# Four edits to a two-layer graph kernel: the mixer's product beside the second convolution, part of a normalisation on ScalarE, later reads of attention's records, later softmax parts

### Which function is being tuned?

```python
xn = _layernorm(x)
x = x + gnn0(xn) + mix0(xn)          # gnn0: gcn_conv, relu, gcn_conv
x = x + ffn0(_layernorm(x))          # gate: argmax of x @ gate_w + gate_b, 8 experts
xn = _layernorm(x)
x = x + gnn1(xn) + mix1(xn)          # gnn1: gat_conv (4 heads), batchnorm, elu, gat_conv (1 head)
x = x + ffn1(_layernorm(x))

def gcn_conv(x, ...):                # norm = dinv[src] * w * dinv[dst]
    return segment_sum(norm[:, None] * (x @ W)[src], dst) + b

def mix0(x):                         # q, k, v = x @ Wqkv; k and v normalised per head
    return ((q @ (k.T @ v)) / n) @ Wout.T + bout

def gat_conv(x, ...):                # e = leaky_relu(es[src] + ed[dst])
    p = exp(e - segment_max(e)[dst])
    return segment_sum(h[src] * (p / segment_sum(p)[dst]), dst) + b
```

### What does the change do?

There are four parts. (1) The product of `xn` with `k.mix` leaves `stage_mid`: a new side object, `MixProduct`, computes it for one block in each pass of the second convolution, and writes the result over `xn`; `stage_mid` adds it to x for a whole group at once. (2) In `stage_mid` the last step of the layer norm is done on ACT as scale and bias, where DVE did it before. (3) In `stage_gat` the reads of the first two chunks of records are issued behind the store of the fifth group instead of the first. (4) In `stage_gat` three softmax parts on ACT move to later steps, and the small operation that waits for one of them on DVE becomes a part of its own, seven steps later.

```diff
+class MixProduct:
+    def sync(self, sp, s):
+        sp.sem_inc(s.turned, 1)
+        with self.nc.sync.Fori(0, NB) as i:
+            sp.wait_ge(s.turned, i + 1)
+            sp.dma_start(s.staged[:, :], s.xn[:, bass.ds(i, 1), :].rearrange("p a d -> p (a d)")).then_inc(s.stage_ready, 16)
+    def pe(self, pe, s, i, h):
+        first = isinstance(i, int)
+        if h == 0:
+            if not first:
+                pe.wait_ge(s.copied, i)
+            pe.wait_ge(s.stage_ready, 16 * i + 16)
+            for c in range(2):
+                last = self.nc.tensor.transpose(s.pt[:, c * P:(c + 1) * P], s.staged[:, c * P:(c + 1) * P], self.k.ident[:, :])
+            last.then_inc(s.turned, 1)
+            return
+        pe.wait_ge(s.copied, i + 1)
+        if not first:
+            pe.wait_ge(s.kept, i)
+        for c in range(2):
+            last = self.nc.tensor.matmul(s.po[:, 0:D], s.xt[:, c * P:(c + 1) * P], self.k.mix[:, c, :], start=(c == 0), stop=(c == 1))
+        last.then_inc(s.made, 1)
+    def act(self, act, s, i):
+        act.wait_ge(s.turned, i + 2)
+        act.wait_ge(s.made, i + 1)
+        self.nc.scalar.activation(s.xt[:, :], s.pt[:, 0:D], ACT.Copy).then_inc(s.copied, 1)
+    def scale(self, dve, s, i):
+        dve.wait_ge(s.made, i + 2)
+        self.nc.vector.tensor_copy(s.xn[:, bass.ds(i, 1), :], s.po[:, 0:D].unsqueeze(1)).then_inc(s.kept, 1)
...
 stage_mid:
-                    for src, at in ((acc, 0), (rows, 2)) if kind == "row" else ((rows, 0),):
+                    for src, at in ((acc, 0),) if kind == "row" else ((rows, 0),):
...
-                    for at, rhs in ((0, w_sb), (2, k.mix)):
+                    for at, rhs in ((0, w_sb),):
...
+                    nc.vector.tensor_tensor(x, x, xn[:, g * CG:(g + 1) * CG, :], ALU.add).then_inc(v, c.one())
+                    dve.wait_ge(v, c.n)
                     for j in range(CG):
                         b = g * CG + j
                         dve.wait_ge(made, b + 1)
-                        nc.vector.tensor_tensor(x[:, j, :], po[:, b % PO, D:2 * D], x[:, j, :], ALU.add).then_inc(mixed, 1)
-                        dve.wait_ge(mixed, b + 1)
...
+                    if g:
+                        dve.wait_ge(normed, g * CG)
                     group_moments(nc, dve, v, c, stats, mean[:, :], var[:, :], t[:, :])
...
-                    for j in range(CG):
-                        b = g * CG + j
-                        nc.vector.tensor_scalar(xn[:, b, :], acc[:, b, 0:D], mean[:, j:j + 1], rstd[:, j:j + 1],
-                                                ALU.subtract, ALU.mult).then_inc(normed, 1)
+                    nc.vector.scalar_tensor_tensor(out=mean[:, :], in0=mean[:, :], scalar=-1.0, in1=rstd[:, :], op0=ALU.mult, op1=ALU.mult
+                                                   ).then_inc(normable, 1)
...
                         nc.scalar.activation(dev[:, :], var[:, :], ACT.Sqrt).then_inc(rooted, 1)
+                        act.wait_ge(normable, i + 1)
+                        for j in range(CG):
+                            nc.scalar.activation(xn[:, i * CG + j, :], acc[:, i * CG + j, 0:D], ACT.Identity, scale=rstd[:, j:j + 1],
+                                                 bias=mean[:, j:j + 1]).then_inc(normed, 1)
 stage_gat, VectorE:
-                    if c:
-                        dve.wait_ge(kept_done, c)
-                        nc.vector.tensor_scalar(loss[:, c % 2, :], kept_share[:, :], -1.0, None, ALU.add).then_inc(loss_done, 1)
+                def take_loss(c):
+                    dve.wait_ge(kept_done, c)
+                    nc.vector.tensor_scalar(loss[:, c % 2, :], kept_share[:, :], -1.0, None, ALU.add).then_inc(loss_done, 1)
...
-                    for offset, part in ((-18, local_maxima), (-15, across_steps), (-12, shift_scores)):
+                    for offset, part in ((-18, local_maxima), (-15, across_steps), (-12, shift_scores), (-5, take_loss)):
 stage_gat, SyncE:
-                    if g == 0:
-                        bring_first = True
+                    if g == 4:
                         for c in range(2):
                             sp.wait_ge(rec_out[0], 64)
                             sp.dma_start(rec[:, c, :], chunk_rows[c * PP:(c + 1) * PP, :]).then_inc(rec_in[c], 16)
 stage_gat, ScalarE:
-                    for offset, part in ((-11, keep), (-9, exponentiate), (-5, place)):
+                    for offset, part in ((-7, exponentiate), (-6, keep), (-3, place)):
 gps_two_layers:
-                stage_aggregate(nc, k, "conv1", table[1], acc, k.weight)
+                stage_aggregate(nc, k, "conv1", table[1], acc, k.weight, side=MixProduct(xn))
```

More of the change, by code:

```diff
@@ L433, in dve_end, with __init__, open, pe_start @@
                 v.tensor_scalar(self.k.dots[r, g, a * DH0:(a + 1) * DH0], s.dots[r, c:c + DH0], 1.0 / NODES, None, ALU.mult)
+class MixProduct:
+    def __init__(self, xn):
+        self.xn = xn
+    def open(self, nc, k, ctx):
+        self.nc, self.k = nc, k
+        sb, ps, sem = allocators(nc, ctx, "mixrow")
+        self.staged, self.xt = sb("staged", [P, D]), sb("xt", [P, D])
+        self.pt, self.po = ps("pt", [P, 512]), ps("po", [P, 512])
+        self.stage_ready, self.turned, self.copied, self.made, self.kept = (sem(n) for n in ("stage_ready", "turned", "copied", "made", "kept"))
+        return self
+    def sync(self, sp, s):
[3 more added lines that the diff above has]
+            sp.dma_start(s.staged[:, :], s.xn[:, bass.ds(i, 1), :].rearrange("p a d -> p (a d)")).then_inc(s.stage_ready, 16)
+    def pe_start(self, pe, s):
+        pe.sem_inc(s.made, 1)
+    def pe(self, pe, s, i, h):
[14 more added lines that the diff above has]
+        last.then_inc(s.made, 1)
+    def pe_end(self, pe, s):
+        pass
+    def act_start(self, act, s):
+        pass
+    def act(self, act, s, i):
+        act.wait_ge(s.turned, i + 2)
+        act.wait_ge(s.made, i + 1)
+        self.nc.scalar.activation(s.xt[:, :], s.pt[:, 0:D], ACT.Copy).then_inc(s.copied, 1)
+    def act_end(self, act, s):
+        pass
+    def dve_start(self, dve, s):
+        pass
+    def vary(self, dve, s, i):
+        pass
+    def scale(self, dve, s, i):
+        dve.wait_ge(s.made, i + 2)
+        self.nc.vector.tensor_copy(s.xn[:, bass.ds(i, 1), :], s.po[:, 0:D].unsqueeze(1)).then_inc(s.kept, 1)
+    def dve_end(self, dve, s):
+        pass
 RING = 4
@@ L983, in stage_mid @@
         xin = sb("xin", [P, 2, CG, D])
-        xt = sb("xt", [P, XT, 4 * P])
+        xt = sb("xt", [P, XT, 2 * P])
         xg = sb("xg", [P, XT, 2 * P])
@@ L1007, in stage_mid @@
         loaded, x_there, stored, numbered, sent = sem("loaded"), [sem("x_there0"), sem("x_there1")], sem("stored"), sem("numbered"), sem("sent")
-        turned, copied, made, finished, mixed = sem("turned"), sem("copied"), sem("made"), sem("finished"), sem("mixed")
+        turned, copied, made, finished, normable = sem("turned"), sem("copied"), sem("made"), sem("finished"), sem("normable")
         v, rooted, normed = sem("v"), sem("rooted"), sem("normed")
```

### What does the profiler show before the change?

The page is one execution under the profiler, slowest core; times in us unless marked ns, Lnnn a source line. Parts: engine busy times, 40 slices in busy tenths (PEclk is TensorE's granted clock), DMA queues, the critical chain, the costliest instruction groups (busy, mean ns, idle before and its releaser), DMA issues. The chain is left out here.

```text
span 6456.4 us, 81996 instructions
## 1 busy us (share of the span) xinstructions
PE 4490.9 (70%) x16388; PEld 3021.7 (47%) x16389; DVE 3890.2 (60%) x13154; ACT 2355.2 (36%) x8194; POOL 3615.6 (56%) x3642
## 2 busy tenths in 40 slices
PE   6577777555556686997377777775466666678898
PEld 4454555434444475665144444443244444434566
DVE  8655566555555664334577777776577778765110
ACT  3233333200000022222277777774355445533222
POOL 0477777477777722222667777745777777600232
PEclk7788888777777787998677777777677777788899
DMA  3333333333333332333744444423444444332221
GB/s 137 105 111 111 110 111 111 114 103 104 103 104 103 104 101 75 80 81 86 202 108 116 115 115 117 115 71 86 124 124 127 129 128 129 102 128 83 55 34 26
DMA packets 402467, 675.28 MB, mean 105 GB/s; under 512 B 87335, under 2 KB 285331, under 8 KB 400608
## 3 DMA queue, kind: packets, MB, share of 16 engines
q0 software_dynamic: 181552, 458.16, 27.1%
q1 hardware_dynamic: 204656, 205.41, 10.2%
q10 hardware_dynamic: 15936, 8.23, 0.6%
HBM read 557.34 MB, written 108.96 MB: 103 GB/s over the span
## 5 line engine op out<-in xcount | busy, mean ns | idle before, releaser
L1762 POOL DMA_INDIRECT gat_rows<-table,src_idx x1664 | 1653.5, 994 | 594.1 <-issue 448.6
L157 POOL DMA_INDIRECT conv_rows<-table,tile_src x1568 | 1501.3, 957 | 752.1 <-issue 468.5
L1825 PE MATMUL gat_bank<-gat_rows,gat_hot 128*128 128x264 f32 (+1 forms) x3328 | 1311.6, 532 | 559.6 <-DVE acc L1694 382.3
L191 PE MATMUL conv_part<-conv_rows,conv_hot 128*128 x3328 | 1096.6, 498 | 695.0 <-POOLq L150 609.8
L191 PEld LDWEIGHTS conv_part<-conv_rows,conv_hot 128*128 128x128 f32 x3328 | 825.7, 257 | 974.6 <-issue 815.4
L228 DVE TENSOR_TENSOR acc<-acc,conv_part 128x256 f32 x1664 | 701.2, 421 | 845.1 <-PE conv_part L191 720.4
L1825 PEld LDWEIGHTS gat_bank<-gat_rows,gat_hot 128*128 128x128 f32 x3328 | 749.1, 253 | 902.8 <-DVE acc L1694 584.1
L1869 ACT ACTIVATE gat_rows<-gat_rows 128x64 f32<-128x64 f32 (+1 forms) x4160 | 1164.2, 366 | 0.1
L1694 DVE TENSOR_TENSOR acc<-acc,gat_bank 128x264 f32 (+1 forms) x1664 | 702.9, 422 | 379.3 <-PE gat_bank L1825 220.8
L215 DVE TENSOR_SCALAR conv_hot<-iota,lane,weight 128x128 f32<-128x128 f32 x1664 | 448.6, 358 | 8.4 <-PEq L91 8.4
L1228 ACT ACTIVATE mid_xt<-mid_pt 128x512 f32<-128x512 f32 x49 | 29.1, 596 | 1089.3 <-PE mid_pt L1065 1089.2
(11 more groups left out here) (555 smaller groups left out, 6026.1 us busy)
## 6 DMA issues: line engine op xcount, KB each, us to landing
gat_rows<-table,src_idx POOLq DMA_INDIRECT x1664
conv_rows<-table,tile_src POOLq DMA_INDIRECT x1568, 2.8
experts_w<-in_L_ffn_w SPq DMA_DIRECT2D x16, 1024.0 KB, 10.8
table<-acc SPq DMA_DIRECT2D x14, 896.0 KB, 4.1
gat_rec<-record SPq DMA_DIRECT2D x52, 160.2 KB
experts_x<-slots SPq DMA_DIRECT2D x8, 1032.0 KB, 6.3
slots<-prep_zeros SPq DMA_DIRECT2D x8, 1024.0 KB, 17.1
experts_wd<-in_L_ffn_Wd SPq DMA_DIRECT2D x8, 1024.0 KB
```

Of the source, the lines that this page charges most:

```text
L157: nc.gpsimd.indirect_dma_start(out=rows[:, t % RINGT, :], out_offset=None, in_=table, in_offset=bass.IndirectOffsetOnAxis(ap=k.tile_src[:, ...
L191: nc.tensor.matmul(part[j % BANKS][:, 0:D], hot[:, h, j, :], rows[:, bass.ds(slots[j], 1), :].rearrange("p a d -> p (a d)"), start=True, s ...
L1762: nc.gpsimd.indirect_dma_start(out=rows[:, s % SLOTS, :], out_offset=None, in_=table, in_offset=bass.IndirectOffsetOnAxis(ap=k.src_idx[:, ...
L1825: nc.tensor.matmul(bank[s % BANKS][:, 0:ROW], hot[:, s // G % 2, s % G, :], rows[:, s % SLOTS, :], start=True, stop=True).then_inc(multipl ...
```

### How fast was the old version?

| what | us |
|---|---|
| median of 3 runs (lowest, highest) | 6465.92 (6450.89, 6468.62) |
| the profiled execution, its own time | 6458.15 |
| its span in the profile | 6456.4 |
| PE busy | 4490.9 (70%) |
| DVE busy | 3890.2 (60%) |
| POOL busy | 3615.6 (56%) |
| ACT busy | 2355.2 (36%) |

### Did it help?

The kernel now needs 1.5% less time.

| what | before | after |
|---|---|---|
| median (lowest, highest), us | 6465.97 (6450.89, 6468.62) | 6364.68 (6361.83, 6366.72) |
| ratio after to before, 95% interval | | 0.9848 (0.9831 to 0.9865) |
| profiled span, us | 6456.4 | 6365.0 |
| mean granted TensorE clock | 0.794 | 0.820 |
| POOL busy, us | 3615.6 | 3628.5 |

The table puts the 91.4 us in their places. Each length is the difference between two starts in the trace, of the first or last instruction of the kind named; "att. 1" and "att. 2" are the two attention layers.

A forecast was written before the change was run, and what follows sets the result against it. It took TensorE, then VectorE's routing chain, to bound the middle stage, and gathers the second convolution and the attentions' possible gain. Terms: 35 - 2 + 30 + 3 + 6 = 72 us off 6466, giving 6394 us; 6335 to 6445 in 8 of 10 cases.

The forecast's parts named there:

- The first attention, 30 us of at most 60: First attention's steps: later softmax parts let ACT run ahead, winning about half of a 60 us bound from POOL's gather pace.
- The middle stage, 35 us: Middle stage: about 74 us of TensorE work leaves, VectorE's routing chain and ACT round trip then limit; 35 us less.
- The second convolution, 2 us more: Second convolution: paced by gathers, 784 in 1040 us; four more products and one copy per pass fit beside; 2 us added.
- The start of the attentions, 6 us less: Both attention starts: first record reads held the queue 13 us ahead of node loads, mostly hidden; 6 us less for both.
- The second attention, 3 us less: Second attention: gathers already near POOL's own pace, 1.31 us each, so little to win from later softmax parts; 3 us.
- The way to the other side: Exponential delays TensorE about 1 us in 104 chunks, side work slows convolution 40 us; about 6500 us; slower 0.04.

### Why was the prediction right, with two of its terms off?

**The main cause of the outcome.** The measured gain of 101 us (ratio 0.9848) comes mostly from the first attention: its 832 steps went from 1131.0 to 1058.1 us. Of the whole change, the later softmax parts alone, in the kernel before, gave 1058.2 us there and took 75 us off the run (ratio 0.988). With the exponential and the placing alone moved later in the kernel before, the steps took 1079.6 us, 51.4 us less, and with the placing alone put back in the changed kernel 1058.2 us; so the exponential's move brings the larger part, and the kept share's the last 20 us behind it. Moved alone, the kept share brought nothing. ACT, in its instruction order, stands at the exponential until VectorE has got to its part 12 steps ahead of the chunk. With the exponential 9 steps ahead, ACT can be no more than 3 steps in front of VectorE at that point; 7 steps ahead, it can be 5. The kept share has the same kind of wait, for a VectorE part 15 steps ahead. The smaller of the two leads tells the runs apart:

| kept share, exponential (steps ahead) | lead at each | smallest | steps of att. 1, us |
|---|---|---|---|
| -11, -9 (before) | 4, 3 | 3 | 1131.0 |
| -6, -9 | 9, 3 | 3 | 1137.8 |
| -11, -7 | 4, 5 | 4 | 1079.6 |
| -6, -7 (the change) | 9, 5 | 5 | 1058.1 |

The four other kernels with -6 and -7 took 1057.3 to 1058.2 us.

The trace shows what the lead is good for. In one chunk of the kernel before, ACT and TensorE read (start, length, engine and line, and in brackets the idle time before and what ended it):

```profile
3699.97 0.20 ACT L1836 ACTIVATE gat_kept_share<-gat_grown 1x4 f32<-1x4 f32 x1 [4.46 <-DVE gat_grown L1650]
3700.09 2.00 ACT L1869 ACTIVATE gat_rows<-gat_rows 128x64 f32<-128x64 f32 x8
3702.82 0.42 ACT L1840 ACTIVATE gat_pq<-gat_pq 64x256 f32<-64x256 f32 x1 [0.73 <-DVE gat_pq L1663]
```

```profile
3701.28 2.17 PE L1825 MATMUL gat_bank<-gat_rows,gat_hot 128*128 128x264 f32 x4 [0.89 <-ACT gat_rows L1869]
3704.33 1.22 PE L1825 MATMUL gat_bank<-gat_rows,gat_hot 128*128 128x264 f32 x2 [0.88 <-ACT gat_rows L1869]
```

VectorE is in its long softmax part and makes ACT wait 4.46 us, then 0.73 us more. When it is done, TensorE has used up the rows that ACT had scaled and waits twice for the next one, 0.89 and 0.88 us. VectorE, which has its sums to catch up with, then gets its products one by one:

```profile
3707.28 0.43 DVE L1694 TENSOR_TENSOR acc<-acc,gat_bank 128x264 f32 x1 [0.90 <-PE gat_bank L1825]
3708.16 0.43 DVE L1694 TENSOR_TENSOR acc<-acc,gat_bank 128x264 f32 x1 [0.45 <-PE gat_bank L1825]
3709.04 0.43 DVE L1694 TENSOR_TENSOR acc<-acc,gat_bank 128x264 f32 x1 [0.45 <-PE gat_bank L1825]
```

But these products do not wait for ACT. TensorE makes them without a gap, ten records for five products (each product leaves two), and needs 0.88 us for each, as its clock is at the lower of its two levels in this stretch (0.50 of full speed in the window from 3702 to 3710 us):

```profile
3705.89 4.62 PE L1825 MATMUL gat_bank<-gat_rows,gat_hot 128*128 128x264 f32 x10
```

This is so over the whole first attention. VectorE waited 127.6 us for products in the 832 steps before, and 103.7 us of that fell on products that TensorE made without a gap ahead of them at the lower level (the second record of such a product lasts 0.65 us, and 0.39 us at the upper level). With the exponential and the placing moved alone it was 49.2 us in all and 4.4 us of this kind, with the whole change 30.5 and 4.8 us. Of the 49.2 us, 36.7 us fell on products at the upper level for which TensorE itself had waited for a row from ACT; the whole change leaves 12.6 us of those. So the step from a lead of 3 to 4 took away waits for a slow TensorE, and that from 4 to 5 waits for ACT's rows. The lower level itself did not go away, 281 of 832 products for 395, but in the changed kernel hardly any of it falls where VectorE stands and waits.

In the changed kernel ACT waits 4.09 us at the exponential, which is two steps later in its own work than it was, and TensorE has rows left when the wait ends; the eight records of the last line below are four products without a gap:

```profile
3611.62 0.42 ACT L1912 ACTIVATE gat_pq<-gat_pq 64x256 f32<-64x256 f32 x1 [4.09 <-DVE gat_pq L1735]
```

```profile
3610.74 1.53 PE L1897 MATMUL gat_bank<-gat_rows,gat_hot 128*128 128x264 f32 x3
3612.20 0.47 PE L1865 MATMUL gat_x<-ident,gat_pq 64*128 64x64 f32 x2
3612.60 3.31 PE L1897 MATMUL gat_bank<-gat_rows,gat_hot 128*128 128x264 f32 x8
```

The memory page of the Trainium skill, "PSUM — Partial Sum Buffer", section "Engine vs sequencer instructions", says that ScalarE's and VectorE's queues are strict FIFO; the trace agrees, as the scaling of rows, which needs nothing of this chunk's exponential, stands behind it for 4.09 us.

Point by point, against what was forecast:

- *The first attention, 30 us of at most 60.* The direction was right (later parts let ACT run further ahead). The term was mis-sized; it measured 72.9 us, more than the bound. Half of the bound was a guess, and the bound was wrong in kind: it took the pace of the gathers, 1.31 us from 689 of them in 900 us of the second attention, as the least that a step can take. That pace was right, the changed kernel gathers every 1.31 us too, but the steps took 1.27 us in the mean, since 64 rows are gathered before the first product and 19 of them were used up by step 728; TensorE never waited for a gather. The prediction did not see that TensorE's clock took part in the cost. It also leaned on the 150.8 us of waits at the kept share. With that part moved alone the first attention got no faster (1137.8 us), so the wait that it read as the cost was not the cost.
- *The middle stage, 35 us.* It measured 29.7 us. The prediction said that with TensorE faster the limit would become VectorE's chain, and it did, only that little of the gain came from TensorE's side. With the layer norm's last step kept on VectorE and the mixer's product moved, the stage took 220.3 us of 229.4, although about 74 us of TensorE work had left it: VectorE's chain had been at most 9 us from setting the pace already. VectorE's books give the larger part: 20.6 us of sums and 16.4 us of normalisation gone, 14.2 us of group-wide sums come, 23 us less of 29.7. The term gave no sum for its 35 us, so that its coming close is in part luck.
- *The second convolution, 2 us more.* It measured 1.2 us more up to its last product, less than the 5.7 us by which this stretch differs between kernels. The gathers set it, and the side work fits beside them; that is two transposes, two products and two copies in each pass, of which the forecast had left out VectorE's copy (20.3 us in all).
- *The start of the attentions, 6 us less, as the first reads of records no longer hold up the loads behind them.* This failed; the first start took 8.9 us more and the second 0.9 us more. The three kernels with late reads needed 109.7 to 112.2 us from the first gather to the first product, the five with early ones 100.4 to 103.8 us. The reads had held back node loads, but in the changed kernel VectorE began its first softmax 87.3 us after the first gather and in the kernel before 85.3 us, so that it was not earlier. What ends the start-up is another chain, ACT's clearing of the sums, an operation of 10.98 us that waits for every record write, as it clears the memory that they read from. The last write to land is SyncE's seventh store of records: where the trace has its landing, it is 89.8, 88.2 and 96.3 us after the first gather, and the clearing begins at 89.9, 88.3 and 96.4 us (the kernel before, the kept share alone, the changed kernel with the layer norm's step on VectorE), while ACT's last mask write has landed 3 to 4 us earlier. SyncE issued that store 78.8 to 81.9 us after the first gather with early reads and 84.1 to 86.3 us with late ones. The clearing begins 72.7 us after the first mask write in the kernel before and 82.1 us in the changed one:

```profile
3147.47 58.89 ACTq L1850 DMA_DIRECT2D record<-acc  x21
3220.15 10.98 ACT L1853 ACTIVATE acc<-before 128x12936 f32<-128x12936 f32 x1 [87.47 <-DMA record<-acc]
```

```profile
3118.40 65.68 ACTq L1922 DMA_DIRECT2D record<-acc  x21
3200.48 10.98 ACT L1925 ACTIVATE acc<-before 128x12936 f32<-128x12936 f32 x1 [96.34 <-DMA record<-acc]
```

- *The second attention, 3 us less.* It measured 1.2 us more. There was nothing to win: here TensorE does wait for gathers, 81.3 us of its weight loads in 850 us of the changed kernel, with only 35 to 37 rows gathered ahead.
- *The way to the other side* was that the exponential, in the same step as its transpose, would hold up TensorE by about 1 us a chunk, and that the side work would slow the convolution by 40 us. TensorE's weight loads do wait there, 23.0 us in 700 us, which is 0.7 us a chunk, but they stood idle at the same place for 21.0 us before, and the convolution did not slow down. The two together are 144 us; added to the forecast they make about 6538 us and not the 6500 us named.

The terms add up to 90 us where the forecast had 72. The range held this, but it was the first attention alone that made up for the start and the middle stage.

What stays open: why the last store comes later when the reads are late. The transfers of that stretch run at a DMA share of 1.0 to 1.1 in both kernels. On what they share, the Trainium skill ("Trainium Kernel Development and Optimization", section "Key Constraints") says that DMAs issued from SP, ACT and POOL run on the same 16 engines and interleave; the full share agrees with that. Which transfers delayed it was not tried. Open too is how much the granted clock brought by itself: it was 0.73 in 900 us of the first attention's steps before and with the kept share moved alone, and 0.80 to 0.83 in the six other kernels. Between 1079.6 and 1058.1 us it was 0.81 in both, so that this part of the gain is not the clock's. For the other 51 us clock and lead changed together: the later exponential brought both, the waits that went away were for products at the lower level, and no run has one without the other.

### What carries over to other kernels?

Where an engine works in order and stands still at several places for the same other engine, the largest wait in the list need not be the one that costs: take away a wait, and the next one takes its time, as 150.8 us did when they became part of 184.3 us. Count instead by how many steps each place lets the engine be ahead; here the smallest number put the kernels in their order, 1131.0 and 1137.8 us at 3 steps, 1079.6 us at 4 and 1057.3 to 1058.2 us at 5. The bound of the gain is the pace of the next engine, unless that engine has worked ahead and its stock outlasts the stretch: here the gathers took 1.31 us each and the steps 1.27 us. An engine that is 91% busy need not hold a stage alone: taking about 74 us of work from TensorE brought 9 us, as VectorE's chain was almost as long, and taking 49 operations of 0.41 us from VectorE then brought 20.6 us. Count what leaves and what comes on each engine that takes turns with another. And before a transfer is moved, look which wait ends the stretch it is in.

### What did the runs show of the hardware that was not expected?

TensorE's granted clock changed where its busy time hardly did, and what that costs depends on who waits. In the first attention's steps it went from 0.73 to 0.81 at nearly the same busy time (666 and 680 of 900 us). In the second attention it went from 0.73 to 0.78 (549 and 545 us busy), and the steps took as long as before, 1063.3 and 1064.5 us. At the lower level two records of a product of 128x264 values take 0.88 us back to back, and the traces show each level as a length of the second record, 0.65 and 0.39 us.

Where work was taken from TensorE, its clock fell. In 120 us of the middle stage it went from 0.94 at 109 us busy to 0.79 at 81 us busy with the mixer's product gone and the layer norm on VectorE, and to 0.82 at 90 us with it on ACT. The three lines are the same window of the kernel before, of that with the layer norm on VectorE, and of the changed kernel:

```profile
2320.00:2440.00 120.00, 108.67 (x651) 95.80 (x649) 91.82 (x325) 44.95 (x88) 23.30 (x21) 0.94 0.34 108
```

```profile
2320.00:2440.00 120.00, 81.17 (x446) 68.71 (x443) 90.73 (x315) 39.90 (x91) 25.67 (x22) 0.79 0.31 99
```

```profile
2320.00:2440.00 120.00, 89.97 (x508) 75.63 (x508) 90.50 (x318) 66.96 (x148) 34.20 (x28) 0.82 0.36 116
```

The mean of one of its remaining products there rose from 413 to 455 ns between the kernel before and the changed one, so a part of the 74 us was given back by the clock as well. VectorE's busy time in the window is nearly the same in all three, 90.5 to 91.8 us, as it should be where its chain is close to the limit in each.

The same normalisation of 128x256 elements took 588 ns on ACT and 407 ns on VectorE; that it was still worth moving is a matter of which engine had the time.
